# Spreading the word sums, look-ups and edge sums differently over the 28 x units of a graph kernel

**Profile.** One profiled execution on the slowest core, in us unless ns is written; L12 is line 12 of the kernel. 1 busy time (PEld: TensorE's weight loads), 2 busy tenths in 40 slices (PEclk: granted clock), 3 DMA queues, 4 the chain that ended last, 5 costly groups with the idle time before them and its releaser, 6 DMA issues. The chain is left out here.

```text
span 1081.2 us, 14248 instructions
## 1 busy us (share of the span) xinstructions
PE 496.2 (46%) x3105; PEld 368.6 (34%) x3128; DVE 739.3 (68%) x2530; ACT 475.2 (44%) x1099; POOL 749.2 (69%) x669
## 2 busy tenths in 40 slices
PE   0543663577767589888772720072015654000000
PEld 0433652455555456565441610062014543000000
DVE  6788778888877678666835856686559983699000
ACT  8544552244333166666552306551665550256200
POOL 6788775377775067777675738675867773777775
PEclk9756765666566589999996755566556786555555
DMA  6896559399997047666455739994999982464111
GB/s 189 231 281 196 148 152 291 109 329 319 285 331 263 6 159 232 211 232 214 170 197 176 251 88 277 285 313 135 283 283 355 333 293 73 153 200 144 52 51 33
DMA packets 224618, 224.99 MB, mean 208 GB/s; under 512 B 19218, under 2 KB 206475, under 8 KB 224495
## 3 DMA queue, kind: packets, MB, share of 16 engines
q1 hardware_dynamic: 193551, 153.22, 45.7%
q0 software_dynamic: 26624, 44.81, 15.2%
q10 hardware_dynamic: 4320, 25.56, 5.8%
HBM read 117.11 MB, written 132.74 MB: 231 GB/s over the span
## 5 line engine op out<-in xcount | busy, mean ns | idle before, releaser
L655 POOL DMA_INDIRECT G<-x_in,srci x196 | 232.3, 1185 | 98.4 <-issue 62.4
L667 POOL DMA_INDIRECT x_and_z_of_nodes<-area,sum_rows x144 | 147.5, 1025 | 80.3 <-ACT area L825 50.5
L853 ACT ACTIVATE area<-area,AC 128x128 f32<-128x128 f32 x299 | 117.5, 479 | 45.9 <-DVE AC L1581 45.9
L798 ACT ACTIVATE UT<-segp,UT 128x1 f32 x56 | 14.6, 261 | 193.3 <-PE segp L1800 192.7
L684 POOL DMA_INDIRECT G<-part_rows,s0r x70 | 80.9, 1156 | 26.9 <-issue 17.4
L1800 PEld LDWEIGHTS segp<-SX,G 128*128 128x128 f32 x392 | 89.7, 309 | 16.2 <-issue 7.7
L1800 PE MATMUL segp<-SX,G 128*128 128x128 f32 x392 | 90.9, 400 | 7.8 <-DMA G<-x_in,srci 4.6
L716 POOL DMA_INDIRECT EC<-x_and_z_of_nodes,idx x60 | 63.9, 1066 | 31.8 <-issue 16.8
L825 ACT ACTIVATE area<-hp,zero,inv 128x512 f32<-128x512 f32 x72 | 53.3, 778 | 70.0 <-DMA x_and_z_of_nodes<-area,sum_rows 36.3
L2022 PE MATMUL segp<-ZERO 128*128 128x390 f16 (+1 forms) x34 | 14.4, 424 | 143.8 <-DVE EC L1601 143.8
L723 POOL DMA_INDIRECT out_rows<-UT,idx x60 | 59.0, 984 | 18.3 <-issue 17.7
(11 more groups left out here) (464 smaller groups left out, 1541.8 us busy)
## 6 DMA issues: line engine op xcount, KB each, us to landing
part_rows<-area SPq DMA_DIRECT2D x36, 768.0 KB
area<-x_and_z_of_nodes SPq DMA_DIRECT2D x30, 832.0 KB, 7.9
x_and_z_of_nodes<-ZERO SPq DMA_DIRECT2D x24, 1024.0 KB
x_and_z_of_nodes<-x_in SPq DMA_DIRECT2D x24, 1024.0 KB
area<-x_in SPq DMA_DIRECT2D x23, 832.0 KB, 7.9
out_rows<-area ACTq DMA_DIRECT2D x23, 832.0 KB, 5.9
part_rows<-ZERO SPq DMA_DIRECT2D x14, 768.0 KB
area<-src_low_rows SPq DMA_DIRECT2D x28, 224.0 KB
```

Source lines behind the costliest of these rows:

```text
L655: g.indirect_dma_start(G[:, slot, 0:D], None, x, bass.IndirectOffsetOnAxis(ap=srci[:, c:c + 1].bitcast(u32), axis=0), bounds_check=last_no ...
L667: g.indirect_dma_start(XZ2, bass.IndirectOffsetOnAxis(ap=sum_rows[:, c:c + 1], axis=0), HS3[:, b, j, 3 * D:4 * D], None, bounds_check=last ...
L853: last = a.activation(XLS[b][:, k], XLS[b][:, k], ACT.Identity, bias=shift[:, b, r:r + 1], scale=rs[:, b, r:r + 1])
```

**Old kernel.**

| what | value |
| --- | --- |
| time, median of 3 (lowest to highest) | 1080.31 us (1079.01 to 1082.19) |
| the profiled execution: its time, its span | 1082.96 us, 1081.2 us |
| VectorE busy | 739.3 us (68%) |
| GpSimd busy | 749.2 us (69%) |
| TensorE matmul busy | 496.2 us (46%) |
| ScalarE busy | 475.2 us (44%) |
| gathers of x rows (line 655), x196 | 232.3 us busy, 1185 ns each, 98.4 us idle before them |
| first and last sum of x rows (line 1800) | 36.1 us and 364.1 us from the start |

**Reference program.**

```python
def _edge_conv(x, src, dst, edge_attr, W, b, denom):
    msg = jnp.concatenate([x[src], edge_attr], axis=1) @ W + b
    s = jax.ops.segment_sum(msg, dst, num_segments=x.shape[0])
    return s / denom[:, None]
# counts = edges per destination; denom = maximum(counts, 1)
h = _edge_conv(x, src, dst, edge_attr, W0, b0, denom)
outputs = [h]
for W, b in ((W1, b1), (W2, b2), (W3, b3)):
    cat = jnp.concatenate(outputs, axis=1)
    outputs.append(_edge_conv(cat, src, dst, edge_attr, W, b, denom))
# returned: layernorm(x + outputs[-1]) over the last axis
```

**Modification.** Before, six x units each had up to five chunks of word sums behind them (5, 5, 5, 5, 5, 3), then seven had four look-ups each, the flag ranks' two matmuls (which wait for VectorE's arithmetic) came behind the seventh of these, and the last 15 units had two edge chunks each, the very last none. After, five x units have the word sums (5, 6, 5, 6, 6), five the look-ups (the same shares), three x units follow with no chunks, the flag ranks' matmuls standing behind the first of the three, and the last 15 have the edge chunks, one or two each (the first of them one, the very last two). All the work is the same.

```diff
-LOOK_UNIT, EDGE_UNIT = 6, 13
+LOOK_UNIT, RANK_UNIT, EDGE_UNIT = 5, 10, 13
...
+            share = lambda i, n: range(i * UNITS // n, (i + 1) * UNITS // n)
+
             for u in range(UNITS):
                 x_unit(u)
                 if u < LOOK_UNIT:
-                    for c in range(u * 5, min(u * 5 + 5, UNITS)):
+                    for c in share(u, LOOK_UNIT):
                         word_sums(c)
                     if u == LOOK_UNIT - 1:
                         words_done()
                         e.wait_ge(s["tab_ready"], 1)
                         e.sem_inc(s["pe_tick"], 1)
+                elif u < RANK_UNIT:
+                    for c in share(u - LOOK_UNIT, RANK_UNIT - LOOK_UNIT):
+                        look_up(c)
                 elif u < EDGE_UNIT:
-                    for c in range((u - LOOK_UNIT) * 4, min((u - LOOK_UNIT + 1) * 4, UNITS)):
-                        look_up(c)
-                    if u == EDGE_UNIT - 1:
+                    if u == RANK_UNIT:
                         e.wait_ge(s["flags_in"], 3)
                         t.matmul(TP[:, 0:T], tri[:, :], flag[:, 0:T], start=True, stop=True)
                         t.matmul(TP[:, T:2 * T], ones[:, :], flag[:, 0:T], start=True, stop=True).then_inc(s["flags_mm"], 1)
                 else:
-                    for c in range((u - EDGE_UNIT) * 2, min((u - EDGE_UNIT + 1) * 2, UNITS)):
+                    for c in share(u - EDGE_UNIT, UNITS - EDGE_UNIT):
                         edge_chunk(c)
                         list_chunk(c)
```

**Forecast.** VectorE was taken to bound the kernel up to the edge sums' end. Of 11 us saved, late rows take about 6, leaving 5 to 6: 1080.3 - 5.5 = 1074.8 us, range 1069 to 1079.5.

**Effect.** Slower: a run takes 0.66% more time than it did.

The changed kernel took 1086.71 us (median of 24 runs, 1080.33 to 1089.47) where the kernel before took 1078.74 us (24 runs, 1073.28 to 1084.42). The ratio is 1.0066 with a 95% interval of 1.005 to 1.0082: about 7 us slower by the ratio (the medians lie 8.0 us apart), where a gain of 5.5 us was forecast. The profiled execution after took 1087.42 us, with a span of 1085.6 us; the one shown for before took 1082.96 us.

A forecast was written before the change was run, and what follows sets the result against it.

The forecast's parts named there:

- VectorE sets the pace up to the end of the edge sums: Up to the edge sums' end: VectorE bounds, interrupted only where TensorE is busy or waits while VectorE's two-chunk lead is spent.
- The arithmetic begins 11 us earlier: VectorE's arithmetic between look-ups and edge sums: starts about 11 us sooner, from shorter look-ups and word sums together.
- 9 us from the look-ups: Look-ups: two of seven x units and the waits for rows go, shrinking them by about 9 us or a little more.
- 1 us from the word sums: Word sums: one x unit less there brings about 1 us.
- 0.7 us for each of the five units left: Look-ups: VectorE loses only some 0.7 us per x unit, with five or six chunks between units.
- The first edge chunk's rows come some 30 us after the last look-up: Start of edge sums: first edge unit's rows come some 30 us after the last look-up, where wanted after 27.5 us.
- the second edge sum is 6 us late: Second edge chunk: stands behind the next x unit, whose rows come 9.4 us later; VectorE gets its sum about 6 us late.
- Behind that the edge stage is VectorE's again: Edge sums after the second chunk: VectorE sets the pace, since two chunks take it longer than a unit of gathers, 9.4 us.
- The strongest way to the other side: Edge sums: late gathers keep chunks waiting for several units, costing 14 us instead of 6, ending at 1083.5 us; slower: 0.06.

**Why the prediction was wrong.**

**The main cause of the loss.** The gathers of x rows are one stream, issued by GpSimd at 1.3 us each or more, and may run only two x units ahead of TensorE's sums. The change moved one x unit out of the word sums and two out of the look-ups, and so stopped the stream: GpSimd waited 8.61 us ahead of unit 7 (the first unit is 0) and three times over 3 us later, and at 188 us had issued 49 gathers since 100 us instead of 60. From unit 14 to unit 26 it then issued them without a pause, and VectorE's edge sums waited for late x units three times, 3.73, 2.83 and 2.56 us, 9.1 us in all; the stage (from the memset ahead of the edge sums to the reciprocal behind them) took 182.14 us instead of 173.14. It is shown from two sides. With the word sums put back to six x units, and so two empty units left, the kernel took 1076.24 us instead of 1086.71 us. With two edge chunks per unit put back instead, so that each edge chunk stands behind the same or fewer x units, it took 1076.68 us.

In the edge sums neither the late stream nor the new shares cost much alone: with the old shares put back and the stream as late as in the changed kernel the stage took 176.74 us, and with the new edge shares alone, in the kernel before, it took 173.73 us and the kernel 1077.68 us, against 1078.7 us before. In the look-ups the late stream does cost by itself: with the word sums in five x units, the look-ups spread over the eight behind them and nothing else changed, look-ups and arithmetic took 10.6 us longer and the kernel 1090.91 us. The changed kernel escapes most of that with its five x units there (VectorE waited 5.6 us behind them, against 21.1 us behind those eight), and pays in the edge sums.

**VectorE sets the pace up to the end of the edge sums, interrupted where TensorE is busy or waits for rows.** Right. Its waits account for the 9.0 us of the edge stage, and the 5.2 us by which the interval from the word sums to the reciprocal grew is most of the measured 7 to 8 us; where the rest arose is not shown.

**The arithmetic begins 11 us earlier: 9 us from the look-ups, 1 us from the word sums, and some rounding up.** This step failed. From the word sums' end to the memset ahead of the edge sums it took 3.8 us less. VectorE's waits behind x units fell from 11.7 to 5.6 us, where 0.7 us for each of the five units left would have made 3.5 us, and the waits for the look-ups' own rows rose by 1.1 us (2.9 to 4.0). A wait behind an x unit is no full gain when it goes: in another execution of the same order of instructions as before, with only the edge shares changed behind it, the waits behind x units were 5.5 us instead of 11.7 and those for the look-ups' own rows 6.5 instead of 2.9, and the stretch was shorter by 1.8 us only. So 3.8 us is itself uncertain: from the word sums' end to the last pick the two executions with six and seven units took 68.1 and 66.3 us, the three with five and five 64.3, 64.7 and 66.7 us, some 2 us less on average. The word sums gained nothing: they ended at 103.8 us on average, both in four profiled executions with five units and in three with six.

**The first edge chunk's rows come some 30 us after the last look-up, the second edge sum is 6 us late.** The mechanism was right and the size nearly so: the two waits were 3.73 and 2.83 us, 6.56 us in all. The rows of unit 13 were summed 5.0 us after the last gather's end at 195.96 us, not 3.3 us as in the row that this step used. The Trainium skill, "DMA: Bandwidth & Descriptors", section "Anatomy of one DMA — SWDGE (gpsimd) path", puts about 2.0 us of a GpSimd DMA down to set-up and completion, the semaphore firing only when the last byte is confirmed. Here the rows took longer than that from the end of the gather instruction to their sum: 3.0 to 3.3 us for units 10 to 12 before the change, 5.0 us for unit 13 after it. The measurement decides; how much of it is fixed no run here shows.

**Behind that the edge stage is VectorE's again, since two chunks take longer than a unit of gathers.** This failed too, and it cost the third wait, 2.56 us. A unit took 9.4 us to gather at the start, but from 245 to 291 us the changed kernel's units 19 to 22 took 11 to 12 us each: two of the seven gathers lasted 2.2 us in each, the DMA engines' share being 1.07. The trace before had such units too, 19 and 21 with 11.7 and 12.0 us. And the new shares leave 1.87 chunks per x unit, not two: VectorE's 5.15 us per chunk, with some 2.5 us more in every fourth, make about 10.8 us. So the stream could not catch up where it had to, and TensorE, at unit 21, one chunk behind unit 20, waited 3.58 us for rows until 286.31 us. The rows themselves were slow as well: the last gather of unit 21 had ended at 279.51 us, 6.8 us earlier. With the 3.3 us that the forecast took they would have been there at 282.8 us, just when TensorE began to wait (an estimate from these rows).

**The strongest way to the other side: late gathers keep edge chunks waiting for several units, costing 14 us instead of 6, 1083.5 us.** The way was right in kind, and a slower kernel had been given a chance of 0.06. It was not right in size: the late gathers cost 9.0 us, at units 13, 14 and 21 only, and the saving was far below 11 us; that 1083.5 lies within 3.2 us of the measured 1086.71 is luck (and −11 + 14 from 1080.3 makes 1083.3). The whole sum forecast a saving of 11 less a cost of 5 to 6, −5.5 us; the trace has −3.8 + 9.0 = +5.2 us, and the time rose by 7 to 8.

What was left unseen is the other end of the same stream. The trace before showed GpSimd waiting 7.15 and 12.22 us ahead of the gathers of units 15 and 16: that was the slack of the whole chain, and it had been built up while the word sums and look-ups ran. The Trainium skill, "Perfetto Trace Analysis", section "Optimization Strategy", advises interleaving regimes whose most-contended engines differ. The trace agrees in part: the look-ups' x units, put into the arithmetic, did save 3.8 us there in this pair of executions; but it holds only as long as the stream behind the moved work keeps its lead, as the 10.5 us between five and six word units show.

**What stays open.** Putting the flag matmuls behind the second empty unit moved the first wait (3.73 to 0.45 us) into the second (2.83 to 4.67 us); its time, 1083.77 us, is not told apart from 1086.71 us by the intervals. Leaving out the gathers of units 13 and 14 would be the most direct test, and wasn't tried. Nor was a ring of more than two units.

**What to carry to other kernels.**

Before moving work of one engine out of a stage to fill an idle stretch later, follow what is released by it: if each unit frees a buffer for a serial stream of loads, a unit moved later delays every load behind it, and the slack to spend is what the producer waits from there to the point of need, all waits together (here 7.15 + 12.22 = 19.4 us), not the idle time of the engine that is being filled. The runs fit that better than the longest wait alone. Counted from the memset ahead of the edge sums, the gathers of the first edge unit ended 20.4 us ahead of it before; 13.3 us later than that, with six units for the word sums, cost the first edge sum nothing to speak of (0.36 us), 22.4 us later, with the flag matmuls one unit later, cost 0.45 us, and 25.2 us later, in the changed kernel, 3.73 us. Take the producer's rate and the time its rows need to arrive from the stage in which it has to catch up, with the traffic of that stage (here 11 to 12 us per unit instead of 9.4, and 6.8 us instead of 3.3), and compare them with the new demand per unit, not with the old.

**What the runs showed of the hardware that had not been expected.**

The same order of instructions took different times up to the end of the word sums: 105.22 us in the changed kernel's execution and 100.97 us in that with the old edge shares, which differ only behind it. From 36 to 101 us TensorE's granted clock was 0.55 of full speed in the first and 0.65 in the second, between its two levels of 1.2 and 2.4 GHz, with nearly the same DMA share (0.95 and 0.96). The clock alone does not explain it: with the flag matmuls one unit later, again the same order up to there, it was 0.64 and the word sums ended at 104.10 us. This spread is as large as half of the effect looked for, and a comparison of absolute instants of two single executions would have charged 2.2 us to the word sums. Intervals that begin behind it were steadier: for the edge sums, 172.9 to 173.7 us in the three kernels whose rows did not come late; the look-ups still varied by 2 us between executions of one order.

A gather of 128 rows lasted 1.0 us on GpSimd between 105 and 200 us, where the DMA engines' share was about 0.6. While the DMA engines' share was 1.07 and the gathers came without a pause, two in seven lasted 2.2 us; in the kernel before, where GpSimd paused about 1.2 us between units, units 19 and 21 had two such gathers each and units 20 and 22 none. The rows arrived 3.0 to 3.3 us behind the last gather of a unit at units 10 to 12 before the change and 5.9 to 7.3 us behind it at unit 21, in the three traces where TensorE waited for them there.
